# Attention scores of two heads issued side by side in the two row halves of the PE array, one PSUM bank per head

## The chip, the core and the metric

The kernel runs on one core of a Trainium2 chip. TensorE (PE) has a second row in the profile for its weight loads (PEld); VectorE is DVE, ScalarE is ACT, GpSimd is POOL, and SyncE (SP) issues the transfers. The metric is device time in microseconds. The kernel before took 157.57 us (median of two runs, 156.7 and 158.43). The profiled execution took 157.69 us, of which the span from the first to the last recorded instruction is 155.9 us; the rest, 1.79 us, lies around it.

## What is computed

A gated cross-attention block and a gated mixture-of-experts block, on x [4, 256, 128] and a context [4, 256, 96]. The part that the change touches is the attention:

```python
q = ln @ Wq.T;  kv = concat([xn @ Wkv.T, ln @ Wlkv.T])       # per batch: 256 queries, 512 keys
q, k, v = split_heads(q), ...                                # 2 heads of 64
attn = einsum('bhid,bhjd->bhij', rmsnorm(q) * SCALE, rmsnorm(k))
attn = softmax(where(mask, attn, -max));  out = einsum('bhij,bhjd->bhid', attn, v)
x = x + tanh(g_xattn) * (out @ Wo.T + bo)
gates = sigmoid(layernorm(x) @ expert_sel.T)                 # top 4 of 32 experts
x = x + tanh(g_ffn) * sum_e gate_e * relu(xn @ keys_e) @ values_e
```

## The kernel before

Everything stays in SBUF after the loads. The work is cut into stages by batch b = 0..3, and each engine runs its stages in an order written out by hand in a table (PE_ORDER, DVE_ORDER, ACT_ORDER, lines 56 to 98). An engine is a queue: a stage whose wait is not met holds back all that stands behind it in that engine's table. Semaphores carry the dependencies.

For a batch the stages are: `turn_in` and `project` (transposes and projections), `turn_qk` (transposes of normed keys and queries; ACT writes kT_hi and qT_hi, DVE the low parts), `row_max` (four score products of 64 rows and 512 columns, of which DVE takes the maximum), `turn_max`, `weights` (scores again, transposed, with the shift, then Exp on ACT into `prob`), `attend` (prob times values, float32, eight instructions; ACT copies the result to `oT`), `out_proj`, then on DVE the residual x_mid and its statistics (`stats_mid`, `norm_mid`), `turn_mid` (ACT writes xm_hi, DVE xm_lo), `select` (the expert logits; DVE picks the top four and makes `gate`, POOL splits gate in three, `turn_gates` turns it). `up` and `down` of the first half of the tokens (batches 0 and 1) begin when the gates of batch 1 are turned. From there to the end the two halves of the expert block run, 64 products and their splits.

What matters of the stages that change:

- `weights(b, a)` computes head a of batch b: four key tiles of 128, two in each of two PSUM banks (i = 0, 1), and for each key tile a bf16 product with the shift and mask (33 rows, line 774) and three fp32r products (lines 689 to 691, 64 rows). ACT's `weights` (line 621) takes the exponent bank by bank into `prob[:, n % 2]`, n = 2b + a. The unit n has to wait until `attend` of unit n - 2 has read that half of `prob`, that is for the unit two before it:

```python
                    if n >= 2 and i == 0:
                        act.wait_ge(attend_done, n - 1)
```

- Each batch has the PSUM banks 2b and 2b + 1; `bank_of(b, use)` alternates between them.
- POOL's two subtractions of the expert weights (line 327, k_lo and v_lo) start when ACT has made the last quarter of k_hi (`split_keys 3`, line 594). DVE's small tensor_scalar instructions of `out_proj` (line 449) and `stats_mid` (line 469) fall into them.

## Time and profile before

| | |
|---|---|
| time, median of two runs | 157.57 us |
| profiled execution | 157.69 us, span 155.9 us |
| PE busy | 128.0 us (82%), 616 matmuls; weight loads 88.1 us |
| DVE busy | 119.5 us (77%) |
| ACT busy | 81.4 us (52%) |
| POOL busy | 32.5 us (21%) |
| mean granted TensorE clock | 0.912 of full speed |
| score products, lines 774 and 689 to 691 | 128 of 64 or 33 rows, 256 columns |

A busy time is the time in which at least one instruction of the engine is under way; matmuls overlap in the pipeline, so the mean duration of one is longer than the step from one to the next. PEclk, or granted clock, is 1.0 at 2.4 GHz and 0.5 at 1.2 GHz. The chain of work goes back from the last instruction, at each step to what released it. Engines wait much of the time in the first 93 us, and the expert block behind it runs nearly dense.

### The profile page before, as it was taken

How to read it: one execution, taken by the hardware profiler on the slowest of the kernel's cores; microseconds unless marked ns; L12 is line 12 of the kernel's file. 1: busy time of each engine (PE TensorE's matmuls, PEld its weight loads, DVE VectorE, ACT ScalarE, POOL GpSimd, SP SyncE). 2: the span in 40 equal slices, each digit the busy share in tenths (PEclk: the TensorE clock that was granted, in tenths of full speed). 3: DMA queues.
4: the chain of work that ended last, by engine and by line, in shares of the span. 5: the costliest groups of instructions: out<-in, count | busy, mean ns of one | idle time of the engine just before them, and what ended most of it. 6: DMA issues, size and time to landing. Idle time of an engine off the chain costs nothing.

```text
span 155.9 us, 2085 instructions
## 1 busy us (share of the span) xinstructions
PE 128.0 (82%) x616; PEld 88.1 (56%) x616; DVE 119.5 (77%) x331; ACT 81.4 (52%) x187; POOL 32.5 (21%) x43
## 2 busy tenths in 40 slices
PE   6960286599976999257999997898998999999991
PEld 6830134257733588132687865675775767676761
DVE  2859999897686579964845867999988769988752
ACT  5282055748776153060064256565765866867731
POOL 8449990000000029900000500003005000000000
PEclk9997559969999599758699999999999999999999
DMA  4696000000000000000000000000000001000002
GB/s 122 164 388 254 2 0 2 0 2 4 0 0 0 0 0 4 0 0 0 2 0 0 4 0 0 0 0 0 2 0 0 6 0 67 0 0 0 4 2 67
DMA packets 2171, 4.28 MB, mean 27 GB/s; under 512 B 240, under 2 KB 1648, under 8 KB 1904
## 3 DMA queue, kind: packets, MB, share of 16 engines
q1 hardware_dynamic: 2160, 4.15, 7.9%
q8 instruction: 5, 0.08, 0.2%
q14 instruction: 6, 0.05, 0.1%
HBM read 3.63 MB, written 0.52 MB: 27 GB/s over the span
## 4 chain that ended last, share of the span: by engine, by line
PE 61%; DVE 21%; issue 6%; DMA 5%; ACT 4%; SPq 2%; DVEq 0%; ACTq 0%
PE bank L786 11%; PE bank L689 10%; PE bank L690 10%; PE bank L691 10%; DMA cx<-ctx_in 5%; PE bank L841 4%; DVE rsum_g L449 3%; PE bank L745 3%; DVE keys L521 3%; PE bank L718 2%; PE bank L774 2%; PE bank L796 2%; DVE cx L390 2%; DVE var_mid L469 2%; DVE rs_in L362 1%
## 5 line engine op out<-in xcount | busy, mean ns | idle before, releaser
L521 DVE TENSOR_TENSOR keys<-bank,values 128x512 f32<-128x512 f32 x32 | 22.0, 688 | 6.4 <-ACT values L658 6.2
L658 ACT ACTIVATE values<-bank 128x512 f32<-128x512 f32 x32 | 19.1, 597 | 14.6 <-PE bank L691 14.6
L786 PE MATMUL bank<-prob,proj 128*65 128x256 f32 x64 | 20.2, 471 | 5.1 <-ACT prob L621 5.1
L529 DVE TENSOR_TENSOR hid_lo<-keys,hid_hi 128x512 fp32r<-128x512 f32 x32 | 21.9, 685 | 1.4 <-ACT hid_hi L665 1.2
L665 ACT ACTIVATE hid_hi<-keys 128x512 fp32r<-128x512 f32 x32 | 20.1, 629 | 2.0 <-PE bank L691 1.5
L689 PE MATMUL bank<-hid_hi,v_lo 128*128 128x512 f32 x32 | 16.9, 529 | 0.0
L786 PEld LDWEIGHTS bank<-prob,proj 128*65 128x65 f32 x64 | 10.1, 167 | 11.4 <-ACT prob L621 5.4
L429 DVE CUSTOM_DVE_ANT_0 junk<-bank,mask_b 128x512 bf16<-128x512 f32 x16 | 10.4, 690 | 6.3 <-PE bank L745 6.3
L841 PE MATMUL bank<-gateT,expand 96*128 96x512 bf16 x32 | 12.5, 390 | 2.6 <-DVE keys L521 2.6
L689 PE MATMUL bank<-xm_hi,k_lo 128*128 128x512 f32 x32 | 14.0, 438 | 0.0
L630 ACT ACTIVATE oT<-bank 65x256 f32<-65x256 f32 x8 | 3.0, 381 | 18.7 <-PE bank L786 18.7
L691 PE MATMUL bank<-hid_hi,v_hi 128*128 128x512 f32 x32 | 12.6, 395 | 0.0
L690 PE MATMUL bank<-hid_lo,v_hi 128*128 128x512 f32 x32 | 12.6, 394 | 0.0
L690 PE MATMUL bank<-xm_lo,k_hi 128*128 128x512 f32 x32 | 12.6, 394 | 0.0
L691 PE MATMUL bank<-xm_hi,k_hi 128*128 128x512 f32 x32 | 12.5, 392 | 0.0
L621 ACT ACTIVATE prob<-bank 128x512 f32<-128x512 f32 x16 | 9.1, 596 | 5.4 <-PE bank L691 5.3
L327 POOL TENSOR_TENSOR k_lo<-keys,k_hi 128x2048 fp32r<-128x2048 f32 x1 | 4.5, 4545 | 34.0 <-ACT k_hi L594 34.0
L343 POOL CAST gate_p<-gate 128x64 bf16<-128x64 f32 x4 | 1.3, 336 | 46.6 <-DVE gate L510 46.6
L689 PE MATMUL bank<-qT_hi,kT_lo 64*128 64x256 f32 x32 | 11.0, 366 | 0.0
L718 PE MATMUL bank<-wa,xnT 128*128 128x384 f32 x16 | 8.9, 698 | 1.4 <-ACT xnT L569 1.4
L745 PE MATMUL bank<-kT_hi,qT_hi 64*128 64x512 f32 x16 | 6.4, 504 | 4.5 <-DVE mx L429 2.9
L841 PEld LDWEIGHTS bank<-gateT,expand 96*128 96x128 bf16 x32 | 3.1, 96 | 12.1 <-DVE keys L521 8.0
(132 smaller groups left out, 287.6 us busy)
## 6 DMA issues: line engine op xcount, KB each, us to landing
keys<-keys_in SPq DMA_DIRECT2D x1, 1024.0 KB, 9.0
values<-values_in SPq DMA_DIRECT2D x1, 1024.0 KB, 11.0
out<-x_mid SPq DMA_DIRECT2D x4, 128.0 KB, 1.9
wa<-wa_in SPq DMA_DIRECT2D x1, 320.0 KB, 3.2
vecs_x<-x_in SPq DMA_DIRECT2D x1, 256.0 KB, 7.0
cx<-ctx_in SPq DMA_DIRECT2D x2, 96.0 KB, 3.0
cx<-ctx_in SPq DMA_DIRECT2D x1, 192.0 KB, 7.0
wb<-wb_in SPq DMA_DIRECT2D x1, 145.0 KB, 7.0
```

Source lines behind the costliest of these rows:

```text
L429: dve.tensor_tensor_reduce(junk[:, n % 2, :], bank_of(b, ROW_MAX + i)[:, :], mask_b[:, b, :], 1.0, SENTINEL, ALU.add, ALU.max, mx[:, b, i ...
L521: dve.tensor_tensor(hid[:, n % 3, :], gates_bank(n)[:, :], relu[:, n % 2, :], ALU.mult).then_inc(hid_ready, 1)
L529: dve.tensor_tensor(hid_lo[:, n % RING, :], hid[:, n % 3, :], hid_hi[:, n % RING, :].bitcast(F32), ALU.subtract).then_inc(hid_lo_ready, 1)
L658: act.activation(relu[:, n % 2, :], bank[H_BANK[n % 2]][:, :], ACT.Relu).then_inc(relu_ready, 1)
L665: act.activation(hid_hi[:, n % RING, :], hid[:, n % 3, :], ACT.Copy).then_inc(hid_hi_ready, 1)
L689: pe.matmul(o, ll, rh, start=start, stop=False)
L690: pe.matmul(o, lh, rl, start=False, stop=False)
L691: return pe.matmul(o, lh, rh, start=False, stop=stop)
L718: last = pe.matmul(bk[:, 0:G * DH], xnT[:, b, P * i:P * i + P], wa[:, A_LAT:A_LAT + G * DH], start=True, stop=True)
L745: pe.matmul(bank_of(b, ROW_MAX + i)[:, :], qT_hi[rows, b, P * t:P * t + P], kT_hi[rows, b, :], start=True, stop=True).then_inc(max_done, 1)
L786: last = pe.matmul(bank_of(b, UNITS + 3 * a + 2)[0:DH + 1, 0:S], proj[:, b, t, 4 + a, :], prob[:, n % 2, t, :], start=(t == 0), stop=(t == ...
L841: pe.matmul(gates_bank(n)[:, :], expand[:, cc], half(gateT, h), start=True, stop=True).then_inc(spread_done, 1)
```

## The change

`weights(b, i)` now computes both heads for the key tiles 2i and 2i + 1. Head a's scores go to bank 2b + a (`head_bank`). The instructions alternate between the heads, whose operands lie in partitions 0 to 63 and 64 to 127. The number of instructions, their shapes and their rows are the same: 128 score products, 16 exponents of 128x512, 64 attend instructions. ACT's exponent of (b, i) goes through the heads, and `prob` is now indexed by the head a. The order tables of PE and ACT are changed so that the two `attend` stages of a batch stand next to each other, behind the batch's second `weights`.

```diff
+        def head_bank(b, a):
+            return bank[2 * b + a]
...
-            def weights(b, a):                       # ScalarE
-                n = HEADS * b + a
-                for i in range(2):
-                    act.wait_ge(score_done, 2 * n + i + 1)
-                    if n >= 2 and i == 0:
-                        act.wait_ge(attend_done, n - 1)
-                    act.activation(prob[:, n % 2, 2 * i:2 * i + 2, :],
-                                   bank_of(b, UNITS + 3 * a + i)[:, :]..., ACT.Exp).then_inc(prob_ready, 1)
+            def weights(b, i):
+                for a in range(HEADS):
+                    act.wait_ge(score_done, HEADS * (2 * b + i) + a + 1)
+                    if b >= 1 and i == 0:
+                        act.wait_ge(attend_done, HEADS * (b - 1) + a + 1)
+                    act.activation(prob[:, a, 2 * i:2 * i + 2, :],
+                                   head_bank(b, a)[:, :]..., ACT.Exp).then_inc(prob_ready, 1)
...
-            def weights(b, a):                       # TensorE
...
+            def weights(b, i):
+                if i == 0:
+                    pe.wait_ge(shift_set, b + 1)
+                else:
+                    pe.wait_ge(prob_ready, 2 * n)    # n = HEADS * b + i
+                for t in range(2 * i, 2 * i + 2):
+                    for a in range(HEADS):
+                        pe.matmul(o[a], shift_l[shift, b, keys_t], shift_r[shift, b, :], start=True, stop=False)
+                    for a in range(HEADS):
+                        pe.matmul(o[a], kT_lo[rows[a], b, keys_t], qT_hi[rows[a], b, :], start=False, stop=False)
+                    for a in range(HEADS):
+                        pe.matmul(o[a], kT_hi[rows[a], b, keys_t], qT_lo[rows[a], b, :], start=False, stop=False)
+                    for a in range(HEADS):
+                        last = pe.matmul(o[a], kT_hi[rows[a], b, keys_t], qT_hi[rows[a], b, :], start=False, stop=True)
+                        if t == 2 * i + 1:
+                            last.then_inc(score_done, 1)
...
-                pe.wait_ge(prob_ready, 2 * n + 2)    # attend(b, a)
+                pe.wait_ge(prob_ready, 2 * HEADS * b + HEADS + a + 1)
...
 PE_ORDER, the middle lines
-    row_max 3, out_proj 1, attend 2.0, turn_max 3, turn_mid 0, weights 2.1, weights 3.0, turn_mid 1, select 0,
-    attend 2.1, select 1, attend 3.0, out_proj 2, weights 3.1, turn_gates 0, turn_gates 1, attend 3.1, up 0.0,
+    row_max 3, out_proj 1, turn_max 3, turn_mid 0, weights 2.1, weights 3.0, turn_mid 1, select 0, attend 2.0,
+    attend 2.1, select 1, out_proj 2, weights 3.1, turn_gates 0, turn_gates 1, attend 3.0, attend 3.1, up 0.0,
```

The first place in the instruction order is on ACT, from the first exponent of batch 2 to the copy of batch 1's turned activations (xm_hi from bank3). prob is written by the exponents, oT by the copies behind `attend`, ln_mid and rs_mid are statistics. Before:

```order
L621 ACTIVATE prob<-bank5 128x512 [waits attend_done,score_done]
L621 ACTIVATE prob<-bank4 128x512 [waits score_done]
L630 ACTIVATE oT<-bank2 65x256 [waits attend_done]
L630 ACTIVATE oT<-bank5 65x256 [waits out_done_pe,attend_done]
L554 ACTIVATE ln_mid<-var_mid 128x2 [waits var_mid_ready]
L556 ACTIVATE rs_mid<-ln_mid 128x2 [waits act_step]
L638 ACTIVATE xm_hi<-bank1 128x256 [waits xmT_done]
L621 ACTIVATE prob<-bank4 128x512 [waits attend_done,score_done]
L621 ACTIVATE prob<-bank5 128x512 [waits score_done]
L621 ACTIVATE prob<-bank7 128x512 [waits attend_done,score_done]
L621 ACTIVATE prob<-bank6 128x512 [waits score_done]
L638 ACTIVATE xm_hi<-bank3 128x256 [waits xmT_done]
```

And in the changed kernel:

```order
L623 ACTIVATE prob<-bank4 128x512 [waits attend_done,score_done]
L623 ACTIVATE prob<-bank5 128x512 [waits attend_done,score_done]
L632 ACTIVATE oT<-bank2 65x256 [waits attend_done]
L632 ACTIVATE oT<-bank3 65x256 [waits attend_done]
L557 ACTIVATE ln_mid<-var_mid 128x2 [waits var_mid_ready]
L559 ACTIVATE rs_mid<-ln_mid 128x2 [waits act_step]
L640 ACTIVATE xm_hi<-bank1 128x256 [waits xmT_done]
L623 ACTIVATE prob<-bank4 128x512 [waits score_done]
L623 ACTIVATE prob<-bank5 128x512 [waits score_done]
L623 ACTIVATE prob<-bank6 128x512 [waits attend_done,score_done]
L623 ACTIVATE prob<-bank7 128x512 [waits attend_done,score_done]
L640 ACTIVATE xm_hi<-bank3 128x256 [waits xmT_done]
```

The first exponents of batch 2 (banks 4 and 5, at the head) and of batch 3 (banks 6 and 7) now each wait for an `attend` of the batch just before: `attend 1.0` and `1.1`, `attend 2.0` and `2.1`. Before, those of `weights 2.0` waited for `attend 1.0` and those of `weights 3.0` for `attend 2.0`, both of which stood ahead of the scores in PE's order.

The second place is on PE, the end of the work of batches 1 and 2's first scores. L786 or L791 with prob is `attend`, L796 or L801 with oT is `out_proj`, L732 `turn_qk`, L745 or L747 `row_max`. Before, behind `out_proj 0`, `attend 1.0` stood ahead of `turn_qk 3` and of the scores `weights 1.1` and `2.0`:

```order
L796 MATMUL bank<-wb,oT 128x129 x3
L786 MATMUL bank<-prob,proj 65x256 [waits prob_ready]
L786 MATMUL bank<-prob,proj 65x256 x3
L732 MATMUL bank<-ident,sq 128x128 [waits qk_ready,proj_ready]
L732 MATMUL bank<-ident,sq 128x128 x3
```

In the changed kernel, from the last scores of `weights 2.0` to `row_max 3`:

```order
L780 MATMUL bank<-qT_hi,kT_hi 128x256 x2
L791 MATMUL bank<-prob,proj 65x256 [waits prob_ready]
L791 MATMUL bank<-prob,proj 65x256 x3
L791 MATMUL bank<-prob,proj 65x256 [waits prob_ready]
L791 MATMUL bank<-prob,proj 65x256 x3
L747 MATMUL bank<-kT_hi,qT_hi 128x512 [waits qk_lo_ready,qk_hi_ready]
```

Both `attend` stages of batch 1 now stand behind `weights 2.0`. The third place is on PE between `select 0` and `weights 3.1`. Before, `attend 3.0` (the first two rows) stood ahead of `out_proj 2` and `weights 3.1`:

```order
L786 MATMUL bank<-prob,proj 65x256 [waits prob_ready]
L786 MATMUL bank<-prob,proj 65x256 x3
L796 MATMUL bank<-wb,oT 128x129 [waits oT_ready]
L796 MATMUL bank<-wb,oT 128x129 x3
L774 MATMUL bank<-shift_r,shift_l 128x256 [waits prob_ready]
```

In the changed kernel, from `select 0` to `select 1`:

```order
L693 MATMUL bank<-sel_hi,xm_hi 128x32
L791 MATMUL bank<-prob,proj 65x256 [waits prob_ready]
L791 MATMUL bank<-prob,proj 65x256 x3
L791 MATMUL bank<-prob,proj 65x256 [waits prob_ready]
L791 MATMUL bank<-prob,proj 65x256 x3
L691 MATMUL bank<-sel_hi,xm_lo 128x32 [waits xm_lo_ready,xm_hi_ready]
```

Both `attend` stages of batch 2 now stand ahead of `select 1`, and both of batch 3 behind `turn_gates 1`.

## Rows read from the trace of the kernel before

**Rows 1.** The chain of work, start, us, what; 50 to 94 us.
```profile
50.92 3.19 PE bank L786 x8
...
57.72 4.38 DVE rsum_g L449
...
64.21 2.34 DVE var_mid L469
...
68.04 3.64 PE bank L786 x8
...
73.52 0.49 PE bank L745
74.01 1.13 PE bank L796 x8
...
83.25 1.77 PE bank L786 x8
...
90.95 1.94 PE bank L786 x8
```
**Rows 2.** PE in order of time (start, us), first and last of eight steps of `weights 0.0`.
```profile
36.02 0.28 PE L774 MATMUL bank<-shift_r,shift_l 33*128 33x256 bf16 x1
...
36.98 0.28 PE L774 MATMUL bank<-shift_r,shift_l 33*128 33x256 bf16 x1
```
**Rows 3.** Busy time of line 745 by stretch (first two numbers): PE, PEld, clock; a pair, a single.
```profile
43.05:43.55 0.50, 0.49 (x2) 0.18 (x2) 1.00 0.00 0
...
44.30:44.90 0.60, 0.50 (x1) 0.18 (x1) 1.00 0.00 0
```
**Rows 4.** PE in order of time: two neighbouring `select` products of 32 columns.
```profile
82.54 0.26 PE L690 MATMUL bank<-sel_lo,xm_hi 128*128 128x32 f32 x1
82.65 0.26 PE L691 MATMUL bank<-sel_hi,xm_hi 128*128 128x32 f32 x1
```
**Rows 5.** ACT in order of time, around the last quarter of k_hi.
```profile
56.32 0.60 ACT L621 ACTIVATE prob<-bank 128x512 f32<-128x512 f32 x1 [0.36 <-PE bank L691]
56.81 0.62 ACT L594 ACTIVATE k_hi<-keys 128x512 fp32r<-128x512 f32 x1
```
**Rows 6.** POOL in order of time.
```profile
57.52 4.54 POOL L327 TENSOR_TENSOR k_lo<-keys,k_hi 128x2048 fp32r<-128x2048 f32 x1 [34.01 <-ACT k_hi L594]
62.00 4.52 POOL L327 TENSOR_TENSOR v_lo<-values,v_hi 128x2048 fp32r<-128x2048 f32 x1
...
88.93 0.31 POOL L346 TENSOR_TENSOR gate_p<-gate_r,gate_p 128x64 bf16<-128x64 f32 x1
```
**Rows 7.** DVE in order of time: from the normed keys of batch 2 on.
```profile
40.53 1.03 DVE L409 TENSOR_TENSOR sq<-proj,rs_qk 128x512 f32<-128x512 f32 x2
...
56.56 0.29 DVE L438 COPY shift_r<-bank 97x256 bf16<-97x256 bf16 x1
...
74.86 0.48 DVE L444 RECIPROCAL rsum<-bank 128x2 f32<-128x2 f32 x2
...
77.74 0.17 DVE L469 TENSOR_SCALAR var_mid<-mv_mid 128x2 f32<-128x2 f32 x1
...
80.48 0.60 DVE L477 TENSOR_SCALAR xn<-x_mid,mv_mid,rs_mid 128x128 f32<-128x128 f32 x2
...
83.24 0.42 DVE L488 TENSOR_TENSOR xm_lo<-bank,xm_hi 128x256 fp32r<-128x256 f32 x1 [2.17 <-ACT xm_hi L638]
...
85.66 0.21 DVE L498 TENSOR_SCALAR logit<-bank 128x64 f32<-128x64 f32 x1
...
87.64 0.23 DVE L510 SCALAR_TENSOR_TENSOR gate<-left,sig 128x64 f32<-128x64 f32 x1
```
**Rows 8.** ACT in order of time: the copy of batch 1's turned activations.
```profile
82.83 0.38 ACT L638 ACTIVATE xm_hi<-bank 128x256 fp32r<-128x256 f32 x1
```
**Rows 9.** Busy time by stretch: PE, PEld, DVE, ACT, POOL, granted clock, transfers.
```profile
64.80:71.60 6.80, 3.56 (x8) 1.70 (x8) 4.16 (x10) 2.36 (x6) 1.72 (x1) 0.51 0.00 0
75.00:78.40 3.40, 3.40 (x10) 1.84 (x9) 2.55 (x12) 0.00 (x0) 0.00 (x0) 0.51 0.00 0
```

More of the change, by code:

```diff
@@ L57 @@
     turn_in 0, project 0, turn_in 1, project 1, turn_qk 0, turn_in 2, row_max 0, project 2, turn_max 0, turn_qk 1,
-    weights 0.0, turn_in 3, attend 0.0, weights 0.1, turn_qk 2, row_max 1, project 3, row_max 2, turn_max 1,
-    attend 0.1, weights 1.0, turn_max 2, out_proj 0, attend 1.0, turn_qk 3, weights 1.1, weights 2.0, attend 1.1,
-    row_max 3, out_proj 1, attend 2.0, turn_max 3, turn_mid 0, weights 2.1, weights 3.0, turn_mid 1, select 0,
-    attend 2.1, select 1, attend 3.0, out_proj 2, weights 3.1, turn_gates 0, turn_gates 1, attend 3.1, up 0.0,
+    weights 0.0, turn_in 3, weights 0.1, turn_qk 2, row_max 1, project 3, row_max 2, turn_max 1, attend 0.0,
+    attend 0.1, weights 1.0, turn_max 2, out_proj 0, turn_qk 3, weights 1.1, weights 2.0, attend 1.0, attend 1.1,
+    row_max 3, out_proj 1, turn_max 3, turn_mid 0, weights 2.1, weights 3.0, turn_mid 1, select 0, attend 2.0,
+    attend 2.1, select 1, out_proj 2, weights 3.1, turn_gates 0, turn_gates 1, attend 3.0, attend 3.1, up 0.0,
     turn_mid 2, out_proj 3, up 0.1, up 0.2, up 0.3, down 0.0, up 0.4, down 0.1, up 0.5, select 2, down 0.2, up 0.6,
@@ L86 @@
     split_keys 0, sum_qk 1, split_keys 1, project 2, stats_in 3, split_values 0, weights 0.0, turn_qk 1, sum_qk 2,
-    turn_in 3, attend 0.0, weights 0.1, split_values 1, turn_qk 2, split_values 2, split_values 3, project 3,
-    split_keys 2, attend 0.1, sum_qk 3, weights 1.0, split_keys 3, attend 1.0, turn_qk 3, stats_mid 0, weights 1.1,
-    weights 2.0, attend 1.1, attend 2.0, stats_mid 1, turn_mid 0, weights 2.1, weights 3.0, turn_mid 1, select 0,
-    attend 2.1, select 1, attend 3.0, weights 3.1, turn_gates 0, turn_gates 1, stats_mid 2, attend 3.1, up 0.0,
+    turn_in 3, weights 0.1, split_values 1, turn_qk 2, split_values 2, split_values 3, project 3, split_keys 2,
+    attend 0.0, attend 0.1, sum_qk 3, weights 1.0, split_keys 3, turn_qk 3, stats_mid 0, weights 1.1, weights 2.0,
+    attend 1.0, attend 1.1, stats_mid 1, turn_mid 0, weights 2.1, weights 3.0, turn_mid 1, select 0, attend 2.0,
+    attend 2.1, select 1, weights 3.1, turn_gates 0, turn_gates 1, stats_mid 2, attend 3.0, attend 3.1, up 0.0,
     turn_mid 2, up 0.1, split 0.0, up 0.2, split 0.1, up 0.3, split 0.2, up 0.4, split 0.3, stats_mid 3, up 0.5,
@@ L629, in attend @@
                     act.wait_ge(out_done_pe, BT * (b - 1))
-                act.activation(oT[:, b % 2, a, :], bank_of(b, UNITS + 3 * a + 2)[0:DH + 1, 0:S], ACT.Copy).then_inc(oT_ready, 1)
+                act.activation(oT[:, b % 2, a, :], head_bank(b, a)[0:DH + 1, 0:S], ACT.Copy).then_inc(oT_ready, 1)
             def stats_mid(b):
@@ L755, in turn_max @@
                 last.then_inc(mxT_done, 1)
[L757 to L759 removed]
+            def weights(b, i):
+                n = HEADS * b + i
                 if n == 0:
                     pe.wait_ge(mask_ready, 1 + HEADS)
[L762 removed]
+                if i == 0:
                     pe.wait_ge(shift_set, b + 1)
[L764 to L777 removed]
@@ new lines, in weights @@
+                else:
+                    pe.wait_ge(prob_ready, 2 * n)
+                for t in range(2 * i, 2 * i + 2):
+                    cols, keys_t = slice(S * (t % 2), S * (t % 2) + S), slice(P * t, P * t + P)
+                    rows = [slice(DH * a, DH * a + DH) for a in range(HEADS)]
+                    o = [head_bank(b, a)[:, cols] for a in range(HEADS)]
+                    for a in range(HEADS):
+                        shift = slice(DH * a, DH * a + 33)
+                        pe.matmul(o[a], shift_l[shift, b, keys_t], shift_r[shift, b, :], start=True, stop=False)
[7 more added lines that the diff above has]
+                            last.then_inc(score_done, 1)
@@ L783, in attend @@
                     pe.wait_ge(ones_ready, B)
[L784 removed]
+                pe.wait_ge(prob_ready, 2 * HEADS * b + HEADS + a + 1)
                 for t in range(KT):
[L786 removed]
+                    last = pe.matmul(head_bank(b, a)[0:DH + 1, 0:S], proj[:, b, t, 4 + a, :], prob[:, a, t, :],
                                      start=(t == 0), stop=(t == KT - 1))
```

25 lines of the change are left out of this document (4 added, 21 removed).

## Prediction

> **What bounds the kernel now.** I read the page first: PE is busy for 82% of the span, so fewer microseconds on PE look like the whole gain. Then the chain of work, which says where PE is waited for and where it waits [rows 1]. The reader is to see that the first 93 us are a chain through all engines: attend of head 0.1 at the lower clock, then DVE held for 4.38 us at line 449 and for 2.34 us at line 469, an exponent on ACT, then attend 1.1, and so on until attend 3.1 ends at 90.95 + 1.94 = 92.89 us, where the expert block starts. I take that block as unchanged: same instructions, same order, dense. So the change in time is the shift of the end of attend 3.1. Third, the timelines of ACT, DVE and POOL around the places where PE waits [rows 5 to 8], and the granted clock by stretch [rows 9].
>
> **What the pairing saves.** Two steps of eight products apart start at 36.02 and 36.98, 0.12 us for each product of 256 columns [rows 2]. A unit of 16 takes 1.93 us, eight units 15.4 us. Whether two heads overlap is shown already by row_max, whose first two products go to different heads and different banks: with 512 columns each, the pair takes 0.49 us, its weight loads 0.18 us, and a single one 0.50 and 0.18 us [rows 3]. A pair costs what one costs. The other bound: a product of 32 columns still takes 0.11 us from start to start [rows 4], which must be its weight load; if the loads of the heads came one after another, a pair would take 2 x 0.11 = 0.22 us instead of 0.24, and a unit 1.8 us. I take the pair at 0.12 us, since rows 3 show this very pairing, and a unit at 0.96 to 1.0 us: 7.7 us less work on PE. The price of the other end comes below as a rival.
> The Trainium skill ("TensorE: Matmul & The Clock Gate", section LDWEIGHTS) puts a weight load at its number of columns over 1.2 GHz whatever the rows, 107 ns for 128 columns; the 0.11 us step agrees. By that rule alone, with loads in a row, the pairing would save nearly nothing, an estimate of 0.21 us for a pair. Rows 3 speak against loads in a row, since two take 0.18 us together.
>
> **Up to POOL's subtractions, nothing.** weights 0.0 gives back 0.96 us, but turn_in 3 behind it waits for DVE. weights 0.1 now ends near 39.3, and turn_qk 2 cannot begin before about 41.4, since DVE norms the keys of batch 2 from 40.53 to 41.56, keys first [rows 7]: both savings go into waits. turn_qk 2 and row_max 1 start 1.0 us earlier than before. Then both attends of batch 0 stand where one stood, + 1.77 us, and weights 1.0 saves 0.96. Start 50.92 - 1.0 = 49.9, two attends 3.54, and 0 or 1.7 us for a stretch of lower clock: attend 0.1 ends between 53.5 and 55.2 us; before it was 54.11. From that end A: scores A + 1.0, two exponents 0.49 us apart, split_keys 3, POOL starts at A + 2.7. Before it was 57.52 - 54.11 = A + 3.4 [rows 5, 6]. So POOL's start moves by -1.3 to +0.4 us; I take 0. DVE is caught again: its copy at A + 2.45 (56.56 - 54.11) [rows 7] gets through, line 449 follows at about A + 3.3, after POOL has started. So DVE leaves the second subtraction at 66.5 us as before. weights 1.1 and 2.0 lie in this wait on both kernels and save nothing.
>
> **Behind it, three added waits.** (1) attend 1.0 ran inside the DVE stall, now it stands behind weights 2.0, and its exponent (weights 1.1) stands on ACT behind stats_mid 0. attend 1.0 needs one exponent less than attend 1.1 did, so it starts about half a microsecond before 68.04. At 67.5 us, instead of only attend 1.1 (3.64 us at the lower clock from 68.04 [rows 1]), both run: the clock was 0.51 to 71.6 [rows 9], 4.1 us of it do 2.05 us worth of the 3.54 (2 x 1.77), the rest takes 1.5, end 73.1 us instead of 71.68: +1.4 us.
> (2) ACT's exponents of weights 3.0 wait for attend 2.0 and 2.1, because prob is now held by head and not by alternating unit. Behind them on ACT stand turn_mid 1 (xm_hi) and select 0. Timeline: row_max 3 took 74.01 - 71.68 = 2.33 us [rows 1] and now ends at 75.4, out_proj 1 (1.13 us, partly at the lower clock) at 76.4, DVE runs line 444 to line 469 in 77.91 - 74.86 = 3.05 us [rows 7], to 79.5; only then turn_max 3's copy, and weights 3.0 starts at 79.95 and ends at 80.95 (PE waits 2 us there). ACT's statistics and xm_hi of batch 0, DVE's xm_lo and its norming of batch 1 come behind the copy at 79.8 in the same order as before; the norming ended at 81.08 [rows 7], 3.2 us after line 469 had (77.91), of which PE's lateness was some 0.8; so it ends at 79.5 + 2.4 = 81.9. turn_mid 1 and select 0 on PE go to 82.75. attend 2.0 and 2.1: 3.54 us, to 86.3. From here the added wait: exponent, then xm_hi 0.05 + 0.49 later, xm_lo 83.24 - 82.83 = 0.41 after that [rows 7, 8]; DVE's select 0, until then hidden, now comes here: from xm_lo at 83.24 to the gate before the logits at 85.66, about 2.4 to 2.5 us; select 1 from 85.66 to 87.87, 2.2 us [rows 7]; POOL's four steps to 89.24, 1.37 us [rows 6]; turn_gates 0.2. Sum 0.54 + 0.41 + 2.45 + 2.2 + 1.37 + 0.2 = 7.2, so attend 3.0 starts at 93.5. On PE meanwhile: select 1, out_proj 2, weights 3.1 and the turned gates, 2.7 us; it idles 4.5 us.
> (3) Both attends of batch 3 come behind the gates, 3.54 us: end 97.0 us. Before, 92.89: +4.1 us. The pairing's savings in weights 2.1, 3.0 and 3.1 are in this sum and went into the waits.
> **The clock.** Before, PE fell to the lower clock after stretches with row_max or idling [rows 9]; such a stretch of 3.4 us holds 1.7 us worth of work. In the changed kernel PE has three new gaps between 78 and 93 us (2, 1.4 and 2.6 us or more). I count one further lower stretch on an attend pair, 1.3 us (both ends: 0, and 3.4 for two such). Sum +4.1 + 1.3 = +5.4 us on the profiled 157.69, which stands 0.1 above the median: 163.0 us.
>
> **The rivals.**
> - *Weight loads in a row.* A unit stays at 1.8 us. Then split_keys 3 and POOL start at A + 3.6, and DVE's line 449 comes at A + 3.35, before it: DVE is free of the first stall and is held only at line 469, to the end of the first subtraction, some 3.8 us earlier than now. norm_mid 0 and with it row_max 3 are then held until about 69.5, row_max 3 starts there and not at 73.1. The sum: 4.1 - 3.6 = +0.5, 158.2 us. It decides if weights 1.0 takes longer than about 1.5 us. For it: rows 4. Against it: rows 3. The Trainium skill ("SBUF — State Buffer", section SBUF: two separate sides) says that whichever of VectorE and GpSimd starts first holds their shared port for the whole instruction; that is what the 4.38 us of line 449 look like, which ends as POOL's first subtraction does. Chance 0.12.
> - *PE is the bound.* The six units that the chain holds (not 1.1 and 2.0) save 0.96 us each, 151.9 us. For it: they stand in the chain. Against: each gap worked out above. Chance 0.06.
> - *The added wait is half as long.* POOL starts 1.3 us earlier and no further lower stretch comes: +4.1 - 1.3 = +2.8, 160.5 us. Chance 0.12.
> - *The forecast*, +3.2 to +8 us, chance 0.70: its own range 160.9 to 166.
>
> **How the numbers follow.** About 2% (3.15 us) is what a measurement of this kernel can tell from no change. Faster 0.06 (second rival); same 0.24 (first and third); slower 0.70. The range from 158.0 to 166.0 takes in the first and third rivals and leaves out the second and the far end of the forecast, with three lower stretches or more.
>
> **What would show it.** Right: row pairs of a unit in 0.12 us per pair; line 449 again 4 us or more; ACT's exponents of weights 2.0 and 3.0 waiting for line 791; DVE's xm_lo of batch 1 near 87 us instead of 83.24; PE waiting before the gates of batch 1; the first up near 97 us or later. Wrong: line 449 short (first rival), or xm_lo of batch 1 before 85 us, or the expert block taking up the shift.

## The result, and the profile after

The changed kernel takes 169.04 us (median of 11 runs, 167.93 to 171.13), the kernel before 157.55 us (median of 10, 156.51 to 161.93). The ratio is 1.0736, 95% interval 1.069 to 1.0783: 7.4% slower. Forecast were 163.0 us, in a range of 158.0 to 166.0. The direction was right, the loss was about twice the one forecast, and the time lies above the range. All ratios here leave out executions that took over 1.5% longer than the fastest of the same kernel.

The profiled execution took 170.26 us with a span of 168.5 us and a mean granted clock of 0.816; before it was 157.69, 155.9 and 0.912. It was one of the longest of the changed kernel: ten others took 167.93 to 169.42 us with mean clocks from 0.825 to 0.854, so what its rows say of the lower clock is somewhat more than the usual execution has. From the page of the changed kernel, with TensorE's busy time, its granted clock in 40 slices of the span, and the group of the attend products (line 791, before line 786):

```profile
PE 136.0 (81%) x616; PEld 91.6 (54%) x616; DVE 119.4 (71%) x331; ACT 81.1 (48%) x187; POOL 32.5 (19%) x43
...
PEclk9996555589576997558555957999999999999999
...
L791 PE MATMUL bank<-prob,proj 128*65 128x256 f32 x64 | 22.9, 535 | 7.6 <-ACT prob L623 7.6
```

The pairing does what it says. TensorE in order of time: the first products of the two key tiles of `weights 0.0` (start, duration in us; both heads stand in one row, x2):

```profile
35.66 0.28 PE L774 MATMUL bank<-shift_r,shift_l 33*128 33x256 bf16 x2
...
36.14 0.28 PE L774 MATMUL bank<-shift_r,shift_l 33*128 33x256 bf16 x2
```

Eight products, four for each head, take 0.48 us, 0.12 us a pair, where four products took as long [rows 2]. A unit of 16 takes 0.97 us, not 1.93. TensorE is busy longer all the same, since other rows grew. These are its rows where it waited, was waited for, or ran slowly, from the same view; a bracket is the wait ahead of the row and what ended it:

```profile
41.43 1.47 PE L734 MATMUL bank<-ident,sq 128*128 128x128 f32 x6 [1.94 <-DVE sq L412]
...
45.75 2.82 PE L720 MATMUL bank<-wa,xnT 128*128 128x384 f32 x4
...
51.93 5.22 PE L791 MATMUL bank<-prob,proj 128*65 128x256 f32 x16
...
69.95 6.46 PE L791 MATMUL bank<-prob,proj 128*65 128x256 f32 x16 [7.62 <-ACT prob L623]
...
83.46 0.40 PE L774 MATMUL bank<-shift_r,shift_l 33*128 33x256 bf16 x2 [0.53 <-DVE shift_r L441]
...
86.97 6.47 PE L791 MATMUL bank<-prob,proj 128*65 128x256 f32 x16
...
100.49 0.45 PE L828 MATMUL bank<-ident_b,gate_p 128*96 128x128 bf16 x2 [0.37 <-POOL gate_p L349]
100.73 4.71 PE L791 MATMUL bank<-prob,proj 128*65 128x256 f32 x16
...
105.09 0.58 PE L691 MATMUL bank<-xm_hi,k_lo 128*128 128x512 f32 x1
```

The four rows of line 791 with x16 are the attend pairs of batches 0 to 3. At the full clock a pair takes 3.6 us, as later rows show; here they take 5.2, 6.5, 6.5 and 4.7. The last row is the first up unit, at 105.09 us; before it started at 92.54. That shift, 12.55 us, is the whole difference of the two profiled times (12.57); the expert block behind it is unchanged.

The granted clock tells which stretches these are. Busy time by stretch of the changed kernel (PE, PEld, DVE, ACT, POOL, clock, transfers):

```profile
35.00:42.00 7.00, 4.26 (x47) 3.21 (x45) 5.38 (x17) 6.53 (x16) 0.00 (x0) 0.96 0.01 2
42.00:50.00 8.00, 7.09 (x19) 3.39 (x17) 3.92 (x12) 4.26 (x12) 0.00 (x0) 0.60 0.00 0
50.00:58.00 8.00, 7.22 (x36) 4.29 (x36) 3.91 (x12) 1.95 (x6) 0.00 (x0) 0.79 0.00 0
58.00:70.00 12.00, 4.30 (x53) 3.51 (x49) 11.02 (x21) 3.65 (x9) 9.00 (x2) 0.81 0.00 1
70.00:84.00 14.00, 12.57 (x54) 7.95 (x56) 7.61 (x30) 2.85 (x9) 0.00 (x0) 0.62 0.00 1
84.00:94.00 10.00, 9.45 (x38) 5.96 (x34) 1.40 (x6) 1.98 (x4) 0.00 (x0) 0.56 0.00 0
94.00:106.00 12.00, 10.50 (x54) 7.58 (x55) 7.85 (x40) 4.25 (x14) 2.24 (x8) 0.72 0.00 1
```

The kernel before, the same stretches up to 94 us:

```profile
35.00:42.00 7.00, 6.93 (x49) 5.12 (x48) 5.41 (x17) 5.80 (x15) 0.00 (x0) 1.00 0.01 2
42.00:50.00 8.00, 6.03 (x24) 3.03 (x22) 5.00 (x14) 6.04 (x15) 0.00 (x0) 1.00 0.00 0
50.00:58.00 8.00, 7.88 (x42) 5.25 (x42) 5.20 (x19) 2.40 (x6) 0.48 (x1) 0.79 0.00 0
58.00:70.00 12.00, 7.27 (x49) 5.46 (x48) 10.79 (x19) 3.79 (x9) 8.52 (x2) 0.78 0.00 1
70.00:84.00 14.00, 13.10 (x74) 8.66 (x73) 7.79 (x32) 3.99 (x11) 0.00 (x0) 0.82 0.00 1
84.00:94.00 10.00, 9.67 (x63) 7.33 (x62) 7.32 (x38) 3.89 (x12) 2.24 (x8) 1.00 0.01 2
```

The clock has two levels, 2.4 and 1.2 GHz, 1.00 and 0.5 in these rows, so a stretch of length L and clock c holds 2 x (1 - c) x L at the lower one. Summed over 35 to 106 us that is 41 us in the changed kernel (0.6 + 6.4 + 3.4 + 4.6 + 10.6 + 8.8 + 6.7) and 13.7 us before (3.4 + 5.3 + 5.0; from 94 us on it is at 1.00). Read in steps of 1 us, the clock stands at 0.50 in five stretches of the changed kernel: from 41.5 to 48.3, 51.7 to 55.2, 65.4 to 75.6, 79.0 to 92.7 and 96.1 to 102.9 us. Before there were three, from 51.0 to 54.4, 64.7 to 71.5 and 74.9 to 78.3 us.

The rest of the steps, in the rows of ACT, DVE and POOL of the changed kernel. ACT:

```profile
90.73 0.60 ACT L623 ACTIVATE prob<-bank 128x512 f32<-128x512 f32 x1 [5.80 <-PE bank L791]
93.54 0.60 ACT L623 ACTIVATE prob<-bank 128x512 f32<-128x512 f32 x1 [2.22 <-PE bank L791]
94.04 0.38 ACT L640 ACTIVATE xm_hi<-bank 128x256 fp32r<-128x256 f32 x1
```

DVE, then POOL:

```profile
60.04 4.45 DVE L452 TENSOR_SCALAR rsum_g<-rsum,tanh_g 128x4 f32<-128x4 f32 x1
66.61 2.33 DVE L472 TENSOR_SCALAR var_mid<-mv_mid 128x2 f32<-128x2 f32 x1
...
94.45 0.42 DVE L491 TENSOR_TENSOR xm_lo<-bank,xm_hi 128x256 fp32r<-128x256 f32 x1 [8.94 <-ACT xm_hi L640]
```
```profile
59.92 4.54 POOL L330 TENSOR_TENSOR k_lo<-keys,k_hi 128x2048 fp32r<-128x2048 f32 x1 [37.77 <-ACT k_hi L597]
```

The exponents of weights 3.0 wait for both attends of batch 2 and hold ACT for 5.80 and 2.22 us; the copy xm_hi of batch 1 stands behind them, and DVE waits 8.94 us for it. DVE is caught at line 452 (before 449) 0.12 us behind POOL's start, as before [rows 1, 6].

### The profile page after: what moved, and what is told of

The parts are those of the page before. It is cut to its first block, busy times and chain, and to the rows that moved or that the text cites. A ratio compares the mean times of both kernels' runs of the same rounds, so it can differ in the third digit from the quotient of the medians.

```text
span 168.5 us, 2085 instructions
## 1 busy us (share of the span) xinstructions
PE 136.0 (81%) x616; PEld 91.6 (54%) x616; DVE 119.4 (71%) x331; ACT 81.1 (48%) x187; POOL 32.5 (19%) x43
## 4 chain that ended last, share of the span: by engine, by line
PE 55%; DVE 30%; issue 6%; ACT 5%; DMA 1%; POOL 1%; DVEq 0%; ACTq 0%
PE bank L791 13%; PE bank L693 8%; PE bank L692 8%; PE bank L691 8%; PE bank L846 4%; PE bank L747 4%; PE bank L720 3%; DVE rsum_g L452 3%; DVE keys L524 2%; DVE cx L393 2%; DVE xn L389 2%; PE bank L734 2%; DVE var_mid L472 1%; DVE rs_in L365 1%; PE bank L724 1%
## 5 line engine op out<-in xcount | busy, mean ns | idle before, releaser
L791 PE MATMUL bank<-prob,proj 128*65 128x256 f32 x64 | 22.9, 535 | 7.6 <-ACT prob L623 7.6
L791 PEld LDWEIGHTS bank<-prob,proj 128*65 128x65 f32 x64 | 12.4, 202 | 16.7 <-ACT prob L623 7.8
L720 PE MATMUL bank<-wa,xnT 128*128 128x384 f32 x16 | 10.2, 785 | 1.4 <-ACT xnT L572 1.4
L747 PE MATMUL bank<-kT_hi,qT_hi 64*128 64x512 f32 x16 | 7.7, 642 | 3.6 <-DVE mx L432 3.0
L491 DVE TENSOR_TENSOR xm_lo<-bank,xm_hi 128x256 fp32r<-128x256 f32 x4 | 1.7, 421 | 9.5 <-ACT xm_hi L640 9.5
L747 PEld LDWEIGHTS bank<-kT_hi,qT_hi 64*128 64x128 f32 x16 | 3.1, 233 | 8.0 <-DVE mx L432 6.1
```

The costliest lines, as they stand in the source:

```text
L720: last = pe.matmul(bk[:, 0:G * DH], xnT[:, b, P * i:P * i + P], wa[:, A_LAT:A_LAT + G * DH], start=True, stop=True)
L747: pe.matmul(bank_of(b, ROW_MAX + i)[:, :], qT_hi[rows, b, P * t:P * t + P], kT_hi[rows, b, :], start=True, stop=True).then_inc(max_done, 1)
L791: last = pe.matmul(head_bank(b, a)[0:DH + 1, 0:S], proj[:, b, t, 4 + a, :], prob[:, a, t, :], start=(t == 0), stop=(t == KT - 1))
```

## The experiments

Three questions: is the loss the pairing itself (how the products run), the three waits that the new order and the shared prob add, or the lower clock, and what brings that about? The kernel before ran beside each group, on its chip: medians of 158.77 (e1 to e4), 159.2 (e5 to e8), 157.61 (e9 to e11) and 158.71 us (e12), single executions from 156 to 163 us with mean granted clocks from 0.92 to 0.85, and one of 294.32 us at a clock of 1.0, whose cause is not known. So a difference of one point between two groups is not a finding; within a group it may be.

Two things have to be kept in mind when runs are compared. The recorded ratios of e5, e6 and e7 divide by 159.5 us and that of e12 by 156.8 us, the value of the first group; the executions of the kernel before beside them, chosen by the same 1.5%, average 157.8 and 157.7 us. By those the ratios are 1.087, 0.993, 1.036 and 1.038, and they stand below as the ratio by the group. And the profiled executions do not start alike: turn_qk 1, which no edit touches, starts between 32.87 and 35.60 us. So where two profiles are compared, the time from turn_qk 1 to the first up unit counts; it is 70.2 us in the changed kernel and 57.8 us before, and the table at the end of this section has it for every run.

**e1: the heads not alternated.** In each key tile, all four products of head 0 and then the four of head 1; banks, order and waits as in the changed kernel.

```diff
                     for a in range(HEADS):
                         shift = slice(DH * a, DH * a + 33)
                         pe.matmul(o[a], shift_l[shift, b, keys_t], shift_r[shift, b, :], start=True, stop=False)
-                    for a in range(HEADS):
-                        pe.matmul(o[a], kT_lo[rows[a], b, keys_t], qT_hi[rows[a], b, :], start=False, stop=False)
...
+                        last = product(o[a], (kT_hi[rows[a], b, keys_t], kT_lo[rows[a], b, keys_t]),
+                                       (qT_hi[rows[a], b, :], qT_lo[rows[a], b, :]), False, True)
```

> Pairing alone undone: for each key tile the four products of head 0 come first, then the four of head 1; banks, waits and order stay those of the changed kernel. If the waits of the new order are the cause, the scores become longer (a unit of 16 products 1.93 us instead of 0.97) and the time hardly moves from 169.0 us, but for one thing: POOL's first subtraction starts some 0.8 us later, behind DVE's line 452 (now 0.12 us ahead of it), and DVE then escapes the 4.4 us stall: 164.5 to 167 us. If the paired products themselves let the clock fall (half the busy time on PE), it should give back several stretches of lower clock: 160 to 163 us with a mean clock near 0.9 instead of 0.816.

Measured: 170.27 us (167.28 to 170.95), as the changed kernel; from turn_qk 1 to the first up unit it takes the same 70.2 us. It was meant to undo the overlap and did not. TensorE in order of time:

```profile
36.36 0.29 PE L774 MATMUL bank<-shift_r,shift_l 33*128 33x256 bf16 x2
36.40 0.38 PE L691 MATMUL bank<-qT_hi,kT_lo 64*128 64x256 f32 x2
...
36.84 0.29 PE L774 MATMUL bank<-shift_r,shift_l 33*128 33x256 bf16 x2
```

and its weight loads, one row for each head:

```profile
36.36 0.09 PEld L774 LDWEIGHTS bank<-shift_r,shift_l 33*128 33x128 bf16 x1 [0.17 <-issue]
...
36.37 0.09 PEld L774 LDWEIGHTS bank<-shift_r,shift_l 33*128 33x128 bf16 x1
```

A tile still takes 0.48 us, and head 1's first load starts 0.01 us after head 0's, though three products of head 0 stand between them in the program. So the alternation of products is not needed for the overlap, and this run says nothing on the loss; e5 is the real undoing.

**e2: prob fourfold.** Each batch takes turns between two pairs of prob tiles (odd batches use memory of sq that is free then), so that an exponent waits for the attend of two batches before.

```diff
-                    if b >= 1 and i == 0:
-                        act.wait_ge(attend_done, HEADS * (b - 1) + a + 1)
+                    if b >= 2 and i == 0:
+                        act.wait_ge(attend_done, HEADS * (b - 2) + a + 1)
```

> The changed kernel with prob held fourfold (odd batches in memory that is free by then), so that ACT's first exponents of batches 2 and 3 wait for no attend of the batch just before. If step (2) of the prediction is right, xm_hi of batch 1 comes at about 86.5 us instead of 94.0, select 1 follows attend 2.1 at once, DVE's select 0 is hidden again, and attend 3.0 starts 3.0 to 3.5 us earlier: 165 to 166.5 us. If the lost time is only the clock, 168 to 170 us.

Measured: 165.01 us, ratio 1.0531 (1.0485 to 1.0576), 2.1 points under the changed kernel's 1.0736. select 1 stands right behind attend 2.1, attend 3.0 starts at 96.57 and the first up unit at 99.84 us. From turn_qk 1 to the first up unit it takes 4.1 us less. The wait of ACT for line 791 is a real cost of about 3 to 4 us, and no more: 5% of loss remain.

**e3: the long wait filled.** The products of weights 2.0, which stand ahead of the wait of 7.62 us, are done eight times over (only the last round signals); no wait is taken away.

```diff
-                for t in range(2 * i, 2 * i + 2):
+                times = 8 if (b, i) == (2, 0) else 1
+                for run_no, t in ((r, t) for r in range(times) for t in range(2 * i, 2 * i + 2)):
```

> The changed kernel, but the 16 score products of weights 2.0 are computed eight times over into the same banks before they are announced (112 more products, 6.8 us in the wait of 7.6 us before attend 1.0, same result). If the clock falls because PE idles there, attend 1.0 and 1.1 run at full clock, 3.6 us instead of 6.46: 2.9 us less at least, 165 to 166.5 us, and more if row_max 3 and what follows keep the clock too (down to 160). If the paired products don't hold the clock, attends 1.0 and 1.1 stay at 6 us and the time at 168 to 170 us.

Measured: 167.83 us, ratio 1.0721 (1.0642 to 1.0801). The attend pair of batch 1, TensorE in order of time:

```profile
70.77 3.67 PE L792 MATMUL bank<-prob,proj 128*65 128x256 f32 x16 [1.03 <-ACT prob L623]
```

3.67 us where it took 6.46, with a wait that ends as before (35.2 us behind turn_qk 1 for 35.1). The granted clock from 70 to 84 us is 0.98 (0.62 in the changed kernel). So it is TensorE's idling that brings the lower clock behind this wait, and repeated paired products hold the clock there. The first up unit comes 4.2 us earlier, counted from turn_qk 1; yet the median stands only 2.4 us under that of e1 on the same chip, above the 165 to 166.5 us expected, and the ratio moved by 0.15 points. A part of the difference lies outside the span, 2.8 us in this execution and 1.9 to 2.4 in the three others, where the changed kernel has 1.8. By the time alone this run is inconclusive; by the rows it shows the cause at one place.

**e4: only the order tables changed.** attend 1.0 and 1.1, weights 2.1, attend 2.0 and 2.1 stand ahead of row_max 3 on TensorE; on ACT the exponents stand ahead of stats_mid 0.

```diff
-    row_max 3, out_proj 1, turn_max 3, turn_mid 0, weights 2.1, weights 3.0, turn_mid 1, select 0, attend 2.0,
-    attend 2.1, select 1, out_proj 2, weights 3.1, turn_gates 0, turn_gates 1, attend 3.0, attend 3.1, up 0.0,
+    out_proj 1, weights 2.1, attend 2.0, attend 2.1, row_max 3, out_proj 2, turn_max 3, turn_mid 0, weights 3.0, turn_mid 1, select 0, select 1,
+    weights 3.1, turn_gates 0, turn_gates 1, attend 3.0, attend 3.1, up 0.0,
```

> The changed kernel with other order tables: ACT's exponents of weights 1.1 to 2.1 stand ahead of stats_mid 0, and on PE attends 1.0, 1.1, 2.0 and 2.1 stand ahead of row_max 3 and of weights 3.0, so that they fill the time in which DVE is held by POOL. If order and waits are the cause, no attend waits for the stall, ACT's xm_hi of batch 1 waits for none, and the first expert product starts at 88 to 92 us instead of 105: 151 to 156 us. If the pairing itself costs the clock, it stays above 160 us.

Measured: 162.37 us, ratio 1.0279 (1.02 to 1.0357): 4.6 points of the 7.4 go with the order alone, though not all that was expected (151 to 156 us). Three rows of TensorE:

```profile
60.24 3.67 PE L791 MATMUL bank<-prob,proj 128*65 128x256 f32 x16
...
68.38 6.30 PE L791 MATMUL bank<-prob,proj 128*65 128x256 f32 x16 [0.68 <-ACT prob L623]
...
90.61 5.41 PE L791 MATMUL bank<-prob,proj 128*65 128x256 f32 x16
```

Both attends of batch 1 now lie inside DVE's stall at the full clock, but the pairs of batches 2 and 3 run low.

**e5: the pairing undone.** The changed kernel, but each unit does head 0's eight products, waits until they are done, and then head 1's.

```diff
+                for a in range(HEADS):
+                    if a:
+                        pe.wait_ge(score_done, HEADS * n + 1)
```

> The changed kernel with the pairing really undone: head 1's products of a unit wait on a semaphore until head 0's last product is done; banks, waits and order tables as in the changed kernel. PE has 7.7 us more to do. If the pairing made the gaps in which the clock falls, then between 35 and 42 us (units 0.0 and 0.1) the clock now holds, turn_qk 2, row_max 1 and project 3 run at full clock as before the change, and the added work lies in waits: 165 to 168 us, faster than the changed kernel. If in addition POOL's first subtraction starts behind line 452's counterpart (weights 1.0 takes 2 us or more), DVE escapes the 4.4 us stall and the time is 162 to 165. If the clock has nothing to do with the pairing and the units stand on the path, it is slower: 171 to 175 us.

Measured: 173.01 us, ratio 1.075 (1.0627 to 1.0874), 1.087 by the group, against 1.0736 with the pairing. The clock came back only in part: the attend pair of batch 0 took 3.62 us (5.22 in the changed kernel), but those of batches 1 to 3 took 6.03, 6.53 and 5.79 us, and the mean clock is 0.849. And turn_qk 2 ran low although the wait ahead of it is short now:

```profile
40.88 1.51 PE L734 MATMUL bank<-ident,sq 128*128 128x128 f32 x6 [0.76 <-DVE sq L412]
```

TensorE was busy for 0.90 of each microsecond or more from 35 to 40 us, and the clock fell at 40.4. So the overlap is not what lowers the clock, and the length of the one wait does not decide it either; what else does is not shown here. What the pairing is worth in this order is some 2 us: 1.3 points by the group's ratio, 2.0 us between turn_qk 1 and the first up unit (72.2 for 70.2), though nothing by the recorded ratio and 4 us by the medians of different chips. Most of TensorE's 7.7 us fewer go into waits.

**e6 and e7: paired and serial in a fitting order.** e6 has e2's prob and a second order (weights 2.1 and both attends of batch 2 inside DVE's stall, attend 3.0 ahead of the turned gates); e7 is e6 with the units serialised as in e5.

```diff
-    row_max 3, out_proj 1, turn_max 3, turn_mid 0, weights 2.1, weights 3.0, turn_mid 1, select 0, attend 2.0,
-    attend 2.1, select 1, out_proj 2, weights 3.1, turn_gates 0, turn_gates 1, attend 3.0, attend 3.1, up 0.0,
+    weights 2.1, out_proj 1, attend 2.0, attend 2.1, row_max 3, turn_mid 0, out_proj 2, turn_max 3, weights 3.0, turn_mid 1,
+    select 0, select 1, weights 3.1, attend 3.0, turn_gates 0, turn_gates 1, attend 3.1, up 0.0,
```

> Paired heads, fourfold prob, and order tables in which the attention of batches 1 and 2 fills the time in which DVE is held (weights 1.1 to attend 2.1 ahead of row_max 3; on ACT all their exponents ahead of or around stats_mid 0; attend 3.0 ahead of turn_gates). If waits and order are the cause of the loss, 152 to 157 us, not slower than the kernel before. If pairing as such costs the clock whatever the order, 159 us or more.

> The same as e6_paired_order2 with the heads serialised by a semaphore as in e5_serial: what the pairing itself is worth in an order that fits. If the paired products lie on the path there, this one is 2 to 5 us slower than e6; if they lie in waits, the two are within 1.5 us; if the pairing costs the clock, this one is the faster.

Measured: e6 157.23 us, ratio 0.9821 (0.9699 to 0.9944), 0.993 by the group; e7 163.57 us, ratio 1.0247 (1.0165 to 1.0328), 1.036 by the group, both on one chip. Here the pairing is worth 4.3 points, 6.3 us by the medians, more than the 2 to 5 us expected; the profiles have 4.1 us of it ahead of the first up unit. e6 stands 1% under the kernel before by the medians, 2% by the recorded ratio and 0.7% by the group's: no slower, and hardly shown to be faster. Its clock is 0.50 all the way from 42 to 58 us.

**e8: the second order without the pairing.** The kernel before with its own tables changed in the same sense (weights 2.1 and attend 2.0 into the stall).

```diff
-    row_max 3, out_proj 1, attend 2.0, turn_max 3, turn_mid 0, weights 2.1, weights 3.0, turn_mid 1, select 0,
+    attend 2.0, out_proj 1, weights 2.1, row_max 3, turn_mid 0, turn_max 3, weights 3.0, turn_mid 1, select 0,
```

> The kernel before, unpaired as it was, with only the order tables changed in the same sense: on ACT the exponents of weights 1.1 and 2.0 and the copies of attends 1.1 and 2.0 ahead of stats_mid 0, on PE attend 2.0, out_proj 1 and weights 2.1 ahead of row_max 3. Before, PE idled 4.7 us there and attends 1.1 and 2.0 ran at the lower clock for 7 us. If the order around the stall is what decides, 151 to 156 us; if DVE bounds this stretch anyway, 156 to 158.

Measured: 159.5 us, ratio 1.0027 (0.9942 to 1.0113): no change, where 151 to 158 us were expected. DVE's stall is filled (the clock from 58 to 70 us is 0.97, before 0.78), but from 70 to 84 us it is 0.50 (before 0.82) in the profiled execution, the longest of the ten. On the same chip e6 took 157.23: its small lead is not one that this order gives to the unpaired kernel.

**e9: another wait filled.** The changed kernel with fourteen turns of a tile ahead of turn_qk 2, into a bank that is written over.

```diff
+                if b == 2:
+                    pe.wait_ge(proj_ready, 3 * b + 2)
+                    for _ in range(14):
+                        pe.transpose(bank[4][:, 0:P], qk[:, 0, 0:2, :].rearrange("p a d -> p (a d)"), ident[:, :])
```

> The changed kernel with one addition: ahead of turn_qk 2, TensorE turns a 128x128 tile of q and k of batch 0 fourteen times into a bank that turn_qk 2 then writes over; they fill the wait of 1.94 us at 39.5 that stands there since attend 0.0 went behind project 3. It can cost at most some 0.2 us. Theory A (that idle stretch lets the clock fall at 41.5): turn_qk 2, row_max 1 and project 3 run at the full clock (0.83 us instead of 1.47 for the turns, about 1.9 instead of 2.8 for project 3), POOL starts k_hi, k_lo near 57.7 to 58.7 instead of 59.9, and the time is 166.5 to 168, if the later stretches stay. Theory B (the clock falls there for another reason, earlier on): the stretch stays at the low clock, POOL starts at 59.9 to 60.2, the time is 169 to 170.

Measured: 164.85 us, ratio 1.0503 (1.0401 to 1.0605), 2.3 points under the changed kernel, by added work and nothing else. TensorE and POOL:

```profile
39.46 1.75 PE L732 MATMUL bank<-ident,sq 128*128 128x128 f32 x14
41.47 0.85 PE L738 MATMUL bank<-ident,sq 128*128 128x128 f32 x6 [0.27 <-DVE sq L412]
...
49.94 3.62 PE L795 MATMUL bank<-prob,proj 128*65 128x256 f32 x16
```
```profile
56.33 4.55 POOL L330 TENSOR_TENSOR k_lo<-keys,k_hi 128x2048 fp32r<-128x2048 f32 x1 [33.54 <-ACT k_hi L597]
```

turn_qk 2 starts at the same time (41.47 for 41.43) and takes 0.85 us instead of 1.47; the attends of batch 0 take 3.62 instead of 5.22; POOL starts 3.6 us earlier. The clock is 1.00 from 35 to 58 us. Theory A holds and the effect is larger than I had given it, 2.5 us at most. The stretches behind it stay: the next pairs take 5.0, 6.05 and 4.50 us.

**e10 and e11: the same in the fitting order.** e10 is e6 with e9's filling; e11 has eighteen such turns more ahead of weights 3.0.

```diff
+                if n == 6:
+                    for _ in range(18):
+                        pe.transpose(bank[7][:, 0:P], qk[:, 0, 0:2, :].rearrange("p a d -> p (a d)"), ident[:, :])
                 if i == 0:
                     pe.wait_ge(shift_set, b + 1)
```

> The kernel with paired heads, fourfold prob and the second order of the tables (e6), with the same fourteen turns ahead of turn_qk 2. Theory A: the low clock from 41 to 58 us goes or shrinks to a few us, and the time is 154.5 to 156, 1.5 to 2.5 us under that kernel's 157.2. Theory B: 157 to 158.

> As e10, and eighteen such turns more ahead of weights 3.0, into a bank that nobody holds then, where TensorE waited 2.51 us for the copy of shift_r of batch 3 (at 77.7). They take about 2 us at the full clock. Theory A: weights 3.0, the selects, weights 3.1 and attend 3.0 (3.68 us) run at the full clock, which is worth 2 to 3 us on the way to the first up unit: 152.5 to 154.5. Theory B (what sets the first up unit there is not TensorE but ACT and the copies of xm): 154.5 to 156 or as e10.

Measured: e10 154.81 us, ratio 0.9822 (0.9703 to 0.9941), the recorded ratio of e6, but 1.1 points under e6's ratio by the group and 2.4 us under its median, on a chip whose kernel before was 1.6 us faster by the medians too. The rows are clearer than the times: the attend pair of batch 0 and POOL in e6,

```profile
53.15 6.05 PE L796 MATMUL bank<-prob,proj 128*65 128x256 f32 x16
```
```profile
61.98 4.55 POOL L335 TENSOR_TENSOR k_lo<-keys,k_hi 128x2048 fp32r<-128x2048 f32 x1 [38.77 <-ACT k_hi L602]
```

and in e10:

```profile
50.30 3.62 PE L800 MATMUL bank<-prob,proj 128*65 128x256 f32 x16
```
```profile
56.69 4.54 POOL L335 TENSOR_TENSOR k_lo<-keys,k_hi 128x2048 fp32r<-128x2048 f32 x1 [34.24 <-ACT k_hi L602]
```

Counted from turn_qk 1, POOL starts 6.1 us earlier and the first up unit 6.3 us earlier. That overstates the gain, since the profiled execution was the longest of e6 and the shortest of e10; that the filling helps in this order too is shown by the rows, its size isn't.

e11 152.99 us, ratio 0.9738 (0.9621 to 0.9855): 1.8 us under e10 by the medians, 1.3 us by the ratios, on the same chip, and 2.6% faster than the kernel before, the fastest of all. The time is that of theory A, its rows are not: attend 3.0 took 3.45 us (3.67 in e10), and the first up unit starts 52.9 us behind turn_qk 1, where e10 has 52.8. The single executions overlap (151.88 to 154.03 and 153.27 to 155.61 us). So what the eighteen turns give, if anything, isn't shown.

**e12: both waits filled.** The changed kernel with e9's turns and e3's repeated products.

> The changed kernel with both fillings: the fourteen turns ahead of turn_qk 2 (as e9, first up unit at 98.83 us of its span) and the products of weights 2.0 repeated eight times in the long wait (as e3, first up unit at 101.62). Theory A (the waits that the order adds cost what the prediction counted, and the rest of the loss is the lower clock behind idle stretches of TensorE): POOL starts at 56.3 to 57.5, attend 1.0 starts 10 us behind it and both attends take 3.7 us, not 5.0; the first up unit starts at 95.8 to 98, and the ratio to the kernel before is 1.02 to 1.04 (160.5 to 163 us). Theory B (the low clock comes back wherever there is another wait, so holding it twice shifts the loss behind): the attends 2.x and 3.x take over 10.5 us in sum, and the time is no lower than that of e9, 164 to 166 us.

Measured: 164.3 us, ratio 1.0434 (1.0339 to 1.0529), 1.038 by the group; the first lies within e9's interval, the second just under it. The profiled execution was the fastest of the six, 162.2 us, with a span of 159.9 us and a mean clock of 0.915, where the kernel before has 0.912. TensorE:

```profile
65.58 3.67 PE L796 MATMUL bank<-prob,proj 128*65 128x256 f32 x16 [1.03 <-ACT prob L623]
...
78.75 5.13 PE L796 MATMUL bank<-prob,proj 128*65 128x256 f32 x16
...
91.18 5.72 PE L796 MATMUL bank<-prob,proj 128*65 128x256 f32 x16
...
96.55 0.59 PE L691 MATMUL bank<-xm_hi,k_lo 128*128 128x512 f32 x1
```

At the mean clock of the kernel before, the first up unit starts 4.8 us later than there, counted from turn_qk 1 (62.5 for 57.8). The rows bear theory A out for the pair of batch 1 and for the start of the expert block, and so does the ratio by the group; the median lies above A's range, and the pairs of batches 2 and 3 need 10.85 us together, which is B's mark. Two fillings do not cover every wait.

**The profiles side by side.** Start of turn_qk 1 and of the first up unit in each profiled execution, us. From the first up unit to the end of the span it is 63.3 to 63.5 us in every one, so the expert block takes the same time in all of them.

| run | turn_qk 1 | first up | between |
|---|---|---|---|
| before | 34.78 | 92.54 | 57.8 |
| changed | 34.90 | 105.09 | 70.2 |
| e1 | 35.60 | 105.81 | 70.2 |
| e2 | 33.70 | 99.84 | 66.1 |
| e3 | 35.60 | 101.62 | 66.0 |
| e4 | 32.87 | 95.67 | 62.8 |
| e5 | 34.08 | 106.28 | 72.2 |
| e6 | 34.52 | 93.63 | 59.1 |
| e7 | 35.17 | 98.37 | 63.2 |
| e8 | 35.41 | 96.24 | 60.8 |
| e9 | 34.99 | 98.83 | 63.8 |
| e10 | 35.29 | 88.10 | 52.8 |
| e11 | 34.94 | 87.80 | 52.9 |
| e12 | 34.03 | 96.55 | 62.5 |

## Why the prediction was right or wrong

Point by point, the times of the chain as forecast and as measured in the profiled execution; the last column says by how much the lag grew from one row to the next:

| step | forecast, us | measured, us | added to the miss |
|---|---|---|---|
| POOL starts | 57.5 | 59.92 | 2.4 |
| attends of batch 1 end | 73.1 | 76.4 | 0.9 |
| attend 2.0 starts | 82.75 | 86.97 | 0.9 |
| attend 2.1 ends | 86.3 | 93.44 | 2.9 |
| attend 3.0 starts | 93.5 | 100.73 | 0.1 |
| attend 3.1 ends | 97.0 | 105.44 | 1.2 |

The right-hand column sums to 8.4 us; for all of it the forecast had 1.3 us. The median, 169.04 us, lies 1.2 us under this execution, so the miss of a usual execution is 6 us and not 7.

- **The pair's price: right.** 0.12 us a pair and 0.97 us a unit, as the pair of row_max had shown [rows 3]. The rival of weight loads in a row is refuted by the rows of the changed kernel. By the rule of the Trainium skill ("TensorE: Matmul & The Clock Gate", section LDWEIGHTS), a load of 128 columns takes 107 ns; eight loads in a row would be 0.86 us by it, an estimate from the page's figure. The four pairs of a tile took 0.48 us here, so the loads of the two heads do not add up.
- **The savings that go into waits: right, by more than was said.** weights 0.0 and 0.1 saved time that went into the wait ahead of turn_qk 2. e5 says the same of the whole kernel: without the overlap the first up unit starts some 2 us later, not 7.7.
- **DVE's catch at the port: right.** Line 452 took 4.45 us, 0.12 us behind POOL's start. Serial units did not free it either: e5 started POOL at 59.66 us and line 452 took 4.36. The rival let POOL move and held line 452 in place; but that line waits for TensorE's out_proj, which stands behind weights 1.0 as POOL's trigger does, so both move together (e5 has DVE wait 0.28 us for out_proj 0 just ahead of line 452).
- **The three added waits: right.** The long one, from the end of attend 2.1 to attend 3.0, was worked out as 7.2 us and measured 7.3 (93.44 to 100.73). All three together were forecast at + 4.1 us; e12, whose mean clock is that of the kernel before, stands 4.8 us behind it in the profile. That nearness is of one profiled execution and holds two opposite parts (POOL starts 1.4 us earlier than before, counted from turn_qk 1, and the last two attend pairs run partly low), so it supports the sum and does not prove each term. e2 shows the wait of ACT by itself.
- **POOL's start: wrong.** Forecast at + 0 with - 1.3 to + 0.4; measured + 2.4. The working counted "0 or 1.7 us for a stretch of lower clock". There were two such stretches. One fell on the attends of batch 0, as on attend 0.1 before. The other was new: behind the wait of 1.94 us at 39.5 us, turn_qk 2, row_max 1 and project 3 ran at the lower clock. The forecast had named this wait (both savings go into waits), but not what makes most of it. A line of TensorE's table that changed as well took attend 0.0, 1.91 us of dense work, out of this place:

```diff
-    weights 0.0, turn_in 3, attend 0.0, weights 0.1, turn_qk 2, row_max 1, project 3, row_max 2, turn_max 1,
+    weights 0.0, turn_in 3, weights 0.1, turn_qk 2, row_max 1, project 3, row_max 2, turn_max 1, attend 0.0,
```

With it gone and without the overlap (e5) the wait is still 0.76 us. e9 shows the cause: fill the 1.94 us and POOL starts at 56.33, which is within the forecast's own bounds.
- **The clock: the step that failed.** "I count one further lower stretch on an attend pair, 1.3 us." What came in its place was 41 us at the lower clock between 35 and 106 us instead of 13.7, and 8.4 us of cost by the table instead of 1.3, of which 2.4 went through POOL's start. The attend pairs of batches 1 and 2 ran low nearly throughout, 6.46 and 6.47 us for 3.6, and so did weights 2.1, 3.0 and 3.1. The forecast had tied its price to three new gaps of TensorE between 78 and 93 us (2, 1.4 and 2.6 us); the profile has waits of 0.53 and 1.57 us up to 95 us, and the long low stretch began at 79.0 us, ahead of both. Behind the 1.57 us, select 1 still ran at the full clock, and out_proj 2 did not (1.96 us for 1.06 before). So a list of gaps was not enough to say where the clock would be low. Held at two of the places (e12), it gives back 3 to 3.6 points of the 7.4. The upper end was too low for the same reason: it left out "three lower stretches or more", and that was the case that came.
- **That TensorE is the bound: refuted** for this order, as given little chance. In e6's order it is nearly true: there the pairing is worth 6.3 us by the medians.

What stays open: how the 3.8 to 4.3 points that e12 keeps divide between the added waits and the rest of the lower clock, since the last two attend pairs there still ran 3.6 us over their full-speed 7.2; why the clock stayed low from 79.0 to 92.7 us, since no run fills the waits there in the changed kernel's order; and how much of e9's filling, worth 2.3 points there, is left in e6's order. The clock also differs between executions of one kernel (for e8 means from 0.855 to 0.912 with 161.3 and 157.1 us), so a single profile doesn't settle a difference of a point.
